# Graph attention and soft mixture of experts on one core: logits kept in SBUF, dispatch and combine weights made beside the expert weights, up and down of a group in turn

## The chip, the cores and the metric

One NeuronCore of a Trainium2 chip runs the whole program. The metric is the device time of one execution in microseconds. All arithmetic around the change is float32.

## What is computed

Two residual blocks over x of 1250 nodes by 768 features: a two-layer graph attention network over 40,000 edges (not touched by the change), then a soft mixture of 64 experts with 16 slots each. With x the layer-normalised nodes, the second block is (cut from the reference):

```python
phi_n = phi * rsqrt(sum(square(phi), axis=0) + EPS_NORM)
logits = einsum('bmd,npd->bmnp', x, phi_n)
D = softmax(logits, axis=1)                    # over the nodes
C = softmax(logits.reshape(bsz, m, n * p), -1) # over the 1024 slots
Xs = einsum('bmd,bmnp->bnpd', x, D)
hdn = _layernorm(Xs, ln_g, ln_b)
hdn = gelu(einsum('bnpd,ndh->bnph', hdn, w1) + b1)
Ys = einsum('bnph,nhd->bnpd', hdn, w2) + b2
Y = einsum('bsd,bms->bmd', Ys.reshape(bsz, n * p, d), C)
```

w1 is 64 x 768 x 1536 and w2 is 64 x 1536 x 768.

## The kernel before

The nodes are 10 tiles (NT) of 125 (NP). The 1024 slots are 8 groups (ST) of 128, one group being 8 experts of 16 slots. The program is written by hand, engine by engine, with semaphores; each engine's order is the order of its code. After the graph network it has these stages.

**Logits** (PE L1545 to L1592, ACT L809 to L843, DVE L1210 to L1248, POOL L587 to L602). For each tile i, DVE centres the nodes (`centred`, L1213), PE transposes them in 6 pieces (`flip_x`, L1548), ACT copies them to SBUF, PE multiplies with the normalised phi (`product`, 12 products of 512 columns, L1556), ACT copies the 1024 logits (`logits`, L819). DVE takes the tile's maximum over the slots (`slot_softmax`, L1219), ACT the exponential with its sum (L824), DVE scales it (L1223): these are the combine weights. PE transposes the logits (`turn_l`, L1563), from which DVE takes maxima over the nodes (`node_max`, L1227), and then the combine weights (`turn_c`, L1570), which ACT copies to CT (L828). POOL keeps copies of nodes (XH2) and logits (L). PE's order in the loop is flips of i+1, `turn_l` of i-1, product i, `turn_c` of i-1. DVE's is `node_max` of i-1, centring of i+2, `slot_softmax` of i.

**Dispatch** (PE L1600 to L1630, ACT L850 to L870, DVE L1257 to L1302). The node maxima of all 1024 slots are put on a diagonal and broadcast by a product with ones (L1594). For each of the 8 groups DVE subtracts them from the logits (`less`, L1260), ACT takes the exponential (L851), PE sums over the nodes (`sums`, 20 products, L1607), DVE divides and takes mean and deviation (`inputs`, L1267 to L1278), PE transposes (`flip`, L1615), DVE applies gain and bias (`gain`, L1283, L1285). After all eight, POOL fills zeros and writes the first group in spaced form for PE (`spaced`, L614).

**Experts** (PE L1650 to L1706, SP L462 to L492). The weights come from DRAM in slots: 4 experts' pieces, 128 partitions x 4 x 1536, as two DMAs, into a ring of three (RG). SP issues a slot's DMAs when PE has used the one three before (`w_used`). A group has 12 slots (USES) of w1 for `up` and 12 of w2 for `down`, 192 in all. `up` is 12 products per slot into three PSUM banks (L1659). Then ACT copies them (L877), PE transposes 12 pieces (`turn_h`, L1670), DVE adds the bias (L1314), ACT applies Gelu (L883). `down` starts with the bias product (L1679) and has 16 products per slot (L1686). DVE copies the results (L1321), PE multiplies them with the group's combine weights (`combine_part`, 20 products, L1647), and DVE adds each onto the output in X2 (`onto`, L1327). POOL copies a group's combine weights out of CT (L618). The order of phases is up 0, up 1, down 0, up 2, down 1 and so on, ending with up 7, down 6, down 7: the group before last and the last follow one another as down, and SP's slots come in that order. The partial products of a group stand beside the slots of a later phase, two per slot from the second on; those of the last group follow the stream, and then come the writes of the output (L496).

The three waits of SP that matter here:

```python
sp.wait_ge(ds_ready, ST)        # before slot 0
sp.wait_ge(xs_psum, ST + 2)     # before slots 1 and 2
sp.wait_ge(ys_ready, g + 1)     # fetch_b2, before the bias of group g, which is issued before w2 of g
```

Of the kernel before, what the change touches and what calls it, by code (L numbers as in the profile page):

```python
# [11 lines left out]
ACT = mybir.ActivationFunctionType  # L12
# [45 lines left out]
NUNIT2 = 2 * NT  # L58
REGROUPED = [[0], [0]]
# [31 lines left out]
def gnn_ffn(nc, x, src, dst, W1, a_src1, a_dst1, b1, W2, a_src2, a_dst2, b2,  # L91
            phi, ln_g, ln_b, w1, fb1, w2, fb2, out):
    with ExitStack() as ctx:
# [63 lines left out]
        SM = WK + 8536  # L157
# [64 lines left out]
        X2 = at(0, NT, D, parts=NP)  # L222
        CT_OFF = 7760
        CT = at(CT_OFF, ST, NODES)
        XH2_OFF = CT_OFF + 10000
        XH2 = at(XH2_OFF, NT, D + 1, parts=NP)
        L_OFF = XH2_OFF + 7690
        L = at(L_OFF, NT, SLOTS, parts=NP)
        PHT_OFF = XH2_OFF + RING * RW
        assert PHT_OFF >= L_OFF + NT * SLOTS  # L230
        PHT = at(PHT_OFF, KD, SLOTS)
        XGT = at(PHT_OFF, KD, SLOTS)
        CM_OFF = PHT_OFF + 6144
        CMB = at(CM_OFF, SLOTS, parts=NP)
        PRE_OFF = CM_OFF + 1024
        GT = at(PRE_OFF, KD, NEXP)
        BT = at(PRE_OFF + 1152, KD, NEXP)
        FB1T = at(PRE_OFF + 384, KH, NEXP)
        FW = PRE_OFF + 1536
        XC = [at(FW + 768 * s, D, parts=NP) for s in range(2)]  # L240
        XCT = [at(FW + 1536 + 750 * s, KD, NP) for s in range(2)]
        XSW = at(FW, D)
        LC = [at(FW + 3040, SLOTS, parts=NP), at(FW + 5988, SLOTS, parts=NP)]
        CC = [at(FW + 4064, SLOTS, parts=NP), at(CM_OFF, SLOTS, parts=NP)]
        DIAG = at(FW + 3040, ST, 128)
        DC = [at(FW + 1536, NT, 128, parts=NP), at(FW + 2816, NT, 128, parts=NP)]
        SM2 = FW + 5088
        assert SM2 + 900 + SLOTS <= SM, (SM2, SM)
        CMX = at(SM2, ST, NT)
        CMN = at(SM2 + 80, ST)  # L250
        ONES = at(SM2 + 230, 128)
        NRM = at(SM2 + 360, KD, PSLOT)
        NRR = at(SM2 + 456, KD, PSLOT)
        RM = [at(SM2 + 580 + s, 1, parts=NP) for s in range(2)]
        RS = [at(SM2 + 582 + s, 1, parts=NP) for s in range(2)]
        RI = [at(SM2 + 584 + s, 1, parts=NP) for s in range(2)]
        CSI = at(SM2 + 555, 1)
        SST = at(SM2 + 556, 2, 6)
        SMV = at(SM2 + 568, 2)
        SSD = at(SM2 + 570, 1)  # L260
        SRD = at(SM2 + 571, 1)
        SQ = [at(FW + KD * 128 * s, KD, 128) for s in range(2)]
        NRP = at(FW + 3584, ST, KD, PSLOT)
        LDP = [at(FW + 2048, D, parts=NEXP), at(FW + 2816, D, parts=NEXP)]
        LDB = at(F_OFF + 2 * NODES, HID, parts=NEXP)
        assert F_OFF + 2 * NODES + HID <= PHT_OFF
        RG = [at(XH2_OFF + RW * (RING - 1 - s), QUAD, HID) for s in range(RING)]

        assert XH2_OFF + RW * (RING - 1) >= L_OFF
        CTC = at(CM_OFF, NODES)  # L270
        XGS = at(FW - 128, KD, QUAD, PADDED)
        HTS = at(FW + 1024, KH, QUAD, PADDED)
        HS = at(FW + 3328, HID)
        HB = at(FW + 4864, KH, 128)
        YS = at(SM + 128, D)
        B2G = at(FW + 6400, D, parts=GE)
        SEL = at(SM + 900, 128, parts=GE)
        assert CM_OFF + NODES <= PRE_OFF + 384 and FW + 7168 <= SM
# [34 lines left out]
        def w1_done(g):  # L313

            return RING + USES if isinstance(g, int) and g == 0 else g * (2 * USES) + RING

        def w2_done(g):
            return RING + 2 * ST * USES if isinstance(g, int) and g == ST - 1 else g * (2 * USES) + (RING + 3 * USES)

# [26 lines left out]
        xc_ready = sem("xc_ready"); xh2_stored = sem("xh2_stored"); xcT_psum = sem("xcT_psum"); xcT_ready = sem("xcT_ready")  # L348
# [16 lines left out]
        def _(sp):  # L365
# [86 lines left out]
            for a, b in ((0, 112), (112, NP)):  # L452
                sp.dma_start(X2[a:b, :, :], x.rearrange("(t p) d -> p t d", p=NP)[a:b, :, :]).then_inc(x_again, 16)
# [35 lines left out]
            with sp.Fori(ST - 1, ST) as t:  # L489
                fetch_b2(t)  # L490
                fetch(w2, t, t * 2 + 1)
# [1243 lines left out]
```

## Time and profile before

| | us |
|---|---|
| median of 3 runs | 2585.76 |
| lowest and highest | 2585.12, 2588.86 |
| the profiled execution, its time | 2586.9 |
| its span, first to last instruction | 2585.2 |
| PE matmul busy | 1821.7 (70%) |
| DVE, ACT, POOL busy | 808.5, 452.7, 375.7 |

The profile lists busy time, idle time before each group of instructions with what ended it (its releaser), and the chain of waits that ended last. A float32 product appears as two records of PE, so 12 products are x24. PEclk is the TensorE clock granted, as a share of 2.4 GHz. Times in the rows are microseconds from the span's start. A busy engine in a stretch where another is the limit costs nothing.

### The profile page before, as it was taken

How to read it: one execution, taken by the hardware profiler on the slowest of the kernel's cores; microseconds unless marked ns; L12 is line 12 of the kernel's file. 1: busy time of each engine (PE TensorE's matmuls, PEld its weight loads, DVE VectorE, ACT ScalarE, POOL GpSimd, SP SyncE). 2: the span in 40 equal slices, each digit the busy share in tenths (PEclk: the TensorE clock that was granted, in tenths of full speed). 3: DMA queues.
4: the chain of work that ended last, by engine and by line, in shares of the span. 5: the costliest groups of instructions: out<-in, count | busy, mean ns of one | idle time of the engine just before them, and what ended most of it. 6: DMA issues, size and time to landing. Idle time of an engine off the chain costs nothing.

```text
span 2585.2 us, 24507 instructions
## 1 busy us (share of the span) xinstructions
PE 1821.7 (70%) x8949; PEld 793.9 (31%) x8949; DVE 808.5 (31%) x1377; ACT 452.7 (18%) x658; POOL 375.7 (15%) x303
## 2 busy tenths in 40 slices
PE   0798477778999898975566666666656666666666
PEld 0454244345656454531111111211211211112112
DVE  4898899994324222430000100101101001001002
ACT  0001687884321132300000000000000000000000
POOL 4000777774230010000000000000000000000000
PEclk9999788888899998987777977877878878778779
DMA  5001012211040000059999999999999999999988
GB/s 113 1 0 54 26 53 61 63 48 34 30 121 1 0 0 0 0 226 425 425 425 425 425 425 425 425 426 426 425 426 426 425 426 426 426 426 425 426 350 327
DMA packets 133931, 647.40 MB, mean 250 GB/s; under 512 B 19142, under 2 KB 22214, under 8 KB 133873
## 3 DMA queue, kind: packets, MB, share of 16 engines
q1 hardware_dynamic: 133873, 646.65, 61.8%
q8 instruction: 33, 0.54, 0.1%
q14 instruction: 25, 0.20, 0.0%
HBM read 638.80 MB, written 3.98 MB: 249 GB/s over the span
## 4 chain that ended last, share of the span: by engine, by line
DMA 43%; PE 32%; DVE 5%; ACT 4%; issue 3%; SPq 1%; POOL 1%; ACTq 0%; DVEq 0%; PEldq 0%
DMA arena<-in_L_ffn_w_dram 42%; PE ps L1686 6%; PE ps L1659 5%; PE ps L1505 5%; PE ps L1607 4%; PE ps L1556 4%; PE ps L1468 3%; PE ps L1428 2%; SPq L477 1%; ACT ps L697 1%; DVE arena L1092 1%; DMA arena<-row_dram 1%; DVE ps L1051 1%; ACT arena L688 1%; PE ps L1457 1%
## 5 line engine op out<-in xcount | busy, mean ns | idle before, releaser
L1686 PE MATMUL ps<-arena 128*32 128x384 f32 x3072 | 411.2, 699 | 271.0 <-DMA arena<-in_L_ffn_w_dram 271.0
L1659 PE MATMUL ps<-arena 128*32 128x512 f32 x2304 | 358.1, 770 | 238.4 <-DMA arena<-in_L_ffn_w_dram 233.3
L1686 PEld LDWEIGHTS ps<-arena 128*32 128x32 f32 x3072 | 118.9, 145 | 556.6 <-DMA arena<-in_L_ffn_w_dram 351.8
L1428 PE MATMUL ps<-arena 125*97 125x313 f32 x640 | 229.4, 505 | 59.8 <-DVE arena L1092 55.7
L1327 DVE TENSOR_TENSOR arena<-ps,arena 125x384 f32<-125x384 f32 x160 | 89.3, 558 | 503.1 <-PE ps L1647 495.2
L552 POOL TENSOR_TENSOR arena<-arena 125x626 f32<-125x626 f32 x160 | 221.6, 1408 | 48.0 <-ACT arena L688 39.3
L1659 PEld LDWEIGHTS ps<-arena 128*32 128x32 f32 x2304 | 78.5, 132 | 487.1 <-DMA arena<-in_L_ffn_w_dram 307.0
L1321 DVE COPY arena<-ps 128x768 f32<-128x768 f32 x8 | 7.7, 959 | 607.4 <-PE ps L1686 607.4
L618 POOL COPY arena<-arena 128x1250 f32 (+1 forms) x8 | 9.8, 1227 | 1217.8 <-PE ps L1647 1217.8
L1428 PEld LDWEIGHTS ps<-arena 125*97 125x97 f32 x640 | 112.8, 191 | 162.9 <-DVE arena L1092 72.9
L1092 DVE SCALAR_TENSOR_TENSOR arena<-ps,arena 125x626 f32<-125x626 f32 x160 | 128.3, 804 | 28.3 <-ACT ps L697 28.3
L697 ACT ACTIVATE ps<-arena 125x626 f32<-125x626 f32 x160 | 124.5, 778 | 58.7 <-DVE arena L1092 45.5
L1505 PE MATMUL ps<-arena 125*125 125x384 f32 (+1 forms) x400 | 130.4, 486 | 0.8 <-ACT arena L720 0.8
L877 ACT COPY arena<-ps 128x1536 f32<-128x1536 f32 x8 | 11.5, 1439 | 677.6 <-PE ps L1659 677.6
L688 ACT ACTIVATE arena<-arena 125x626 f32<-125x626 f32 x160 | 128.2, 803 | 0.0
L1647 PE MATMUL ps<-arena 128*125 128x384 f32 x320 | 124.2, 514 | 1.1 <-DVE arena L1321 1.1
L883 ACT ACTIVATE arena<-arena 128x768 f32<-128x768 f32 x16 | 12.6, 834 | 630.4 <-PE ps L1686 627.9
L1051 DVE SCALAR_TENSOR_TENSOR ps<-arena,ps 125x626 f32<-125x626 bf16 x128 | 111.2, 868 | 2.2
L1607 PE MATMUL ps<-arena 125*128 125x384 f32 (+1 forms) x320 | 106.8, 494 | 4.1 <-ACT arena L851 4.1
L1556 PE MATMUL ps<-arena 128*125 128x512 f32 x240 | 105.6, 597 | 0.0
L1373 PE MATMUL ps<-arena 125*125 125x500 f16 x320 | 79.4, 397 | 23.7 <-DVE arena L980 23.7
L980 DVE TENSOR_SCALAR arena<-arena 125x500 f16<-125x500 f16 x320 | 86.8, 346 | 18.2 <-PE ps L1373 18.1
(198 smaller groups left out, 1565.0 us busy)
## 6 DMA issues: line engine op xcount, KB each, us to landing
arena<-in_L_ffn_w_dram SPq DMA_DIRECT2D x384, 1536.0 KB, 15.6
arena<-in_x_dram SPq DMA_DIRECT2D x2, 3360.0 KB
arena<-al_dram SPq DMA_DIRECT2D x16, 313.0 KB, 3.8
arena<-row_dram SPq DMA_DIRECT2D x16, 312.5 KB, 3.7
arena<-in_L_gnn_W_dram SPq DMA_DIRECT2D x12, 384.0 KB, 5.8
arena<-row_dram SPq DMA_DIRECT2D x16, 273.4 KB, 4.3
out_dram<-arena SPq DMA_DIRECT2D x5, 672.0 KB
arena<-in_L_ffn_phi_dram SPq DMA_DIRECT2D x1, 3072.0 KB, 28.9
```

The lines of the kernel that those rows point to most:

```text
L552: g.tensor_tensor(RL[u % 4], RL[u % 4], R2B[b % 3][0:NP, :], ALU.add).then_inc(summed, 1)
L688: a.activation(RL[u % 4], ADB[b % 2][0:NP, :], ACT.Relu, scale=1 - SLOPE, bias=ALSU[:, k, h:h + 1]).then_inc(upper_ready, 1)
L697: a.activation(XB[u % 2], two(RL[u % 4]), ACT.Exp, bias=ALSL[:, k, h:h + 1]).then_inc(e_ready, 1)
L1051: v.scalar_tensor_tensor(out=MAXB, in0=edges, scalar=al, in1=MAXB, op0=ALU.add, op1=ALU.max).then_inc(max_step, 1)
L1092: v.scalar_tensor_tensor(out=two(PR[u % 3]), in0=XB[u % 2], scalar=1.0, in1=two(CNT3[:, k, base:base + HSP]), op0=ALU.min, op1=ALU.mult).t ...
L1428: last = m.matmul(OUTB[:, f, :], H1[:, k, b % HEADS, :], PR[u % 3][:, HS2 * f:HS2 * f + HS2], start=(k == 0), stop=(k == NT - 1))
L1505: last = m.matmul(ps[0:NP, 4 + 2 * s + f, 0:HALF + f], P2[k][:, NP * i:NP * i + NP], H2[:, k, f * HALF:f * HALF + HALF + f], start=(k == 0 ...
L1556: last = m.matmul(ps[0:NP, 2 + 2 * s + f, :], XCT[s][:, k, :], PHT[:, k, 512 * f:512 * f + 512], start=(k == 0), stop=(k == KD - 1))
L1607: last = m.matmul(ps[:, 2 * p + f, 0:HALF + f], DC[p][:, k, :], XH2[:, k, f * HALF:f * HALF + HALF + f], start=(k == 0), stop=(k == NT - 1))
L1647: m.matmul(ps[0:NP, 5 + n % NPB, 0:HALF], CTC[:, NP * i:NP * i + NP], YS[:, f * HALF:f * HALF + HALF], start=True, stop=True).then_inc(par ...
L1659: last = m.matmul(ps[32 * q:32 * q + 32, j, :], XGS[:, k, q, PSLOT * b:PSLOT * b + 32], RG[slot][:, q, 512 * j:512 * j + 512], start=(u == ...
L1686: last = m.matmul(ps[32 * q:32 * q + 32, 3 + f, 0:HALF], HTS[:, 2 * k + j, q, PSLOT * b:PSLOT * b + 32], RG[slot][:, q, D * j + HALF * f:D ...
```

## The change

- The logits are copied by ACT straight into L and stay there; the slot maxima (negated), sums and their reciprocals are kept per tile. The softmax over slots is no longer scaled, stored and transposed in the logits loop. POOL's copies go. `flip_x` and `product` of PE follow one another as before, but `turn_l` of i-1 now stands behind product i, and DVE's order is maximum of i, centring of i+2, `node_max` of i-1.
- XH2 goes. The sums use X2 itself, with the exponentials scaled by 1/deviation and the deviation kept in a last column (`std_kept`).
- Only group 0's maxima are broadcast ahead of its sums; DVE subtracts them straight from PSUM in two halves. The other seven groups' maxima are broadcast during group 0's statistics.
- Phases are up 0, down 0, up 1, down 1 and so on. The sums of group p+1 stand beside phase p, for p from 0 to 6, two products per slot. The combine weights of a group are made anew from L (subtraction on DVE, exponential on ACT, 10 transposes on PE, copy on ACT) beside phases 7 to 12, 14 and 15, with the group's partial products behind them; the last group's partial products follow the stream. The additions onto X2 carry the reciprocal sum as a factor.
- SP's first three slots wait for the last gather of the graph network; the bias of a group's down is issued without a wait behind the twelve slots of its w1.
- The whole stage, the tail included, is written without loops.

The diff, cut to its core:

```diff
@@ SP @@
+                if n == 0:
+                    sp.wait_ge(o2_psum, NT)
+                elif n >= RING:
+                    sp.wait_ge(w_used, n - RING + 1)
...
-            def fetch_b2(g):
-
-                sp.wait_ge(ys_ready, g + 1)
-                sp.dma_start(B2G, fb2[bass.ds(g * GE, GE), :]).then_inc(b2g_in, 16)
...
+            for n in range(2 * ST * USES):
+                fetch(n)
+                if n % (2 * USES) == USES - 1:
+                    g = n // (2 * USES)
+                    sp.dma_start(B2G, fb2[g * GE:g * GE + GE, :]).then_inc(b2g_in, 16)
@@ ACT @@
+            def logits(i):
                 act.wait_ge(l_psum, i + 1)
+                a.copy(L[:, i, :].rearrange("p (a n) -> p a n", n=512), ps[0:NP, 2 + 2 * (i % 2):4 + 2 * (i % 2), :]).then_inc(l_stored, 1)
...
+            for p in range(2 * ST):
+                if p in TURNED:
+                    combine_out(TURNED[p])
+                if parts_of(p):
+                    combine_exp(TURNED[p] + 1)
+                if p < DEFER:
+                    spread(p + 1)
+                if p % 2 == 0:
+                    hidden(p // 2)
+                if p + 1 < DEFER:
+                    dispatch(p + 2)
+                elif p + 1 == DEFER:
+                    combine_exp(0)
@@ DVE @@
+            v.tensor_copy(X2[:, :, D:D + 1].rearrange("p t o -> p (t o)"), STD).then_inc(std_kept, 1)
...
+            centred(0)
+            centred(1)
+            for i in range(NT):
+                slot_max(i)
+                if i + 2 < NT:
+                    centred(i + 2)
+                if i >= 1:
                     node_max(i - 1)
...
+            for n in range(2):
+                v.tensor_tensor(rows_of(DC, n), rows_of(L, n)[:, :, 0:128], ps[0:NP, 2, 0:128].unsqueeze(1).to_broadcast([NP, HT, 128]),
+                                ALU.subtract).then_inc(d0_ready, 1)
...
+            for p in range(2 * ST):
+                if p < DEFER:
+                    weighed(p + 1)
+                if 1 <= p <= DEFER:
+                    gain(p)
+                if p < DEFER:
+                    inputs(p + 1)
+                if p + 1 < DEFER:
+                    less(p + 2)
+                elif p + 1 == DEFER:
+                    combine_less(0)
+                if parts_of(p):
+                    for n in range(2 * NT):
+                        onto(TURNED[p], n)
+                        if n == NT:
+                            combine_less(TURNED[p] + 1)
+                if p % 2 == 0:
+                    hidden(p // 2)
+                else:
+                    results(p // 2)
@@ PE @@
+            for i in range(1, NT):
+                if i + 1 < NT:
+                    flip_x(i + 1)
+                product(i)
+                turn_l(i - 1)
+            turn_l(NT - 1)
...
+                if u == 0 and 1 <= p <= DEFER:
+                    flip(p)
+                if p < DEFER and 1 <= u <= NT:
+                    if u == 1:
+                        pe.wait_ge(dsc_ready, p + 1)
+                    sums(p + 1, b, u - 1)
+                if u == 1 and p in TURNED:
+                    turn_c(TURNED[p], b)
+                if u >= 2 and parts_of(p):
+                    part(TURNED[p], 2 * u - 4)
+                    part(TURNED[p], 2 * u - 3)
...
+            for g in range(ST):
+                up(g)
+                turn_h(g)
+                down(g)
+            for n in range(2 * NT):
+                part(ST - 1, n)
```

Here DEFER is 7 and TURNED maps phases 7 to 12 to groups 0 to 5, and 14 and 15 to 6 and 7; `parts_of(p)` holds for phases in TURNED but the last.

The order of the instructions on two engines, at the two places that the prediction rests on. First DVE in the logits loop, from one centring to the next. Before (L1213 centring, L1219 and L1220 maximum and negation, L1222 and L1223 reciprocal and scaling, L1227 node maxima of the tile before):

```order
L1227 TENSOR_REDUCE arena<-ps 128x8 [waits lT_psum]
L1213 TENSOR_SCALAR arena<-arena 125x768 [waits xh2_stored,xcT_psum]
L1219 TENSOR_REDUCE arena<-arena 125x1 [waits lc_ready]
L1220 TENSOR_SCALAR arena<-arena 125x1 [waits logit_c]
L1222 RECIPROCAL arena<-arena 125x1 [waits ce_ready]
L1223 TENSOR_SCALAR arena<-arena 125x1024 [waits logit_c]
```

After (L1154 and L1155 maximum and negation, L1150 centring, L1159 node maxima):

```order
L1154 TENSOR_REDUCE arena<-arena 125x1 [waits l_stored]
L1155 TENSOR_SCALAR arena<-arena 125x1 [waits logit_c]
L1150 TENSOR_SCALAR arena<-arena 125x768 [waits xcT_psum]
L1159 TENSOR_REDUCE arena<-ps 128x8 [waits lT_psum]
```

The centring has moved from ahead of the maximum to behind it, and the maximum waits for ACT's copy of the same tile's logits. On PE, one tile of the same loop, before (L1548 flips, L1563 and L1570 transposes of logits and combine weights, L1556 product):

```order
L1548 MATMUL ps<-arena 128x125 [waits xcT_ready,xc_ready]
L1548 MATMUL ps<-arena 128x125 x5
L1563 MATMUL ps<-arena 128x125 [waits cT_stored,lc_ready]
L1563 MATMUL ps<-arena 128x125 x7
L1556 MATMUL ps<-arena 125x512 [waits lc_ready,xcT_ready]
L1556 MATMUL ps<-arena 125x512 x11
L1570 MATMUL ps<-arena 128x125 [waits cc_ready,cm_taken]
L1570 MATMUL ps<-arena 128x125 x7
```

and after (L1497 flips, L1506 product, L1514 transposes of the logits):

```order
L1497 MATMUL ps<-arena 128x125 [waits xcT_ready,xc_ready]
L1497 MATMUL ps<-arena 128x125 x5
L1506 MATMUL ps<-arena 125x512 [waits l_stored,xcT_ready]
L1506 MATMUL ps<-arena 125x512 x11
L1514 MATMUL ps<-arena 128x125 [waits cm_taken,l_stored]
L1514 MATMUL ps<-arena 128x125 x7
```

The second set of transposes is gone, and the first has moved behind the product. Last, PE after the change from the end of up 0 into down 0 (L1611 up, L1623 transposes of the hidden values, L1635 bias product, L1643 down, L1549 flips of group 1, L1534 sums of group 2):

```order
L1611 MATMUL ps<-arena 32x512 [waits w_in2]
L1611 MATMUL ps<-arena 32x512 x11
L1623 MATMUL ps<-arena 128x128 [waits xg_ready,hs_ready]
L1623 MATMUL ps<-arena 128x128 x11
L1635 MATMUL ps<-arena 128x384 [waits sel_ready,b2g_in,xs_taken,h_ready]
L1635 MATMUL ps<-arena 128x384
L1643 MATMUL ps<-arena 32x384 [waits w_in0]
L1643 MATMUL ps<-arena 32x384 x15
L1549 MATMUL ps<-arena 128x128 [waits xs_ready]
L1549 MATMUL ps<-arena 128x128 x5
```

Before, the phase behind `turn_h` of a group was down of the group ahead of it, whose hidden values were ready; now it is down of the same group, which waits for `h_ready`.

## Rows read from the trace of the kernel before

**Rows 1.** The page's slices, 40 equal ones of the span, DMA's busy tenths

```profile
DMA  5001012211040000059999999999999999999988
```

**Rows 2.** Busy time by stretch: us, busy and instructions per engine, PEclk, DMA share, GB/s

```profile
898.00:1005.00 107.00, 101.51 (x358) 53.03 (x357) 30.72 (x46) 30.23 (x46) 13.71 (x15) 1.00 0.00 0
...
1159.00:1583.00 424.00, 259.40 (x1644) 71.18 (x1644) 18.34 (x25) 10.09 (x10) 4.10 (x7) 0.77 1.02 425
```

**Rows 3.** Timeline of the expert stage: start, us, engine, line; idle before and its releaser

```profile
1159.24 4.23 PE L1659 MATMUL ps<-arena 128*32 128x512 f32 x24 [4.68 <-DMA arena<-in_L_ffn_w_dram]
...
1583.56 2.78 PE L1659 MATMUL ps<-arena 128*32 128x512 f32 x24 [1.97 <-DMA arena<-in_L_ffn_w_dram]
...
2463.60 5.35 PE L1686 MATMUL ps<-arena 128*32 128x384 f32 x32 [3.11 <-DMA arena<-in_L_ffn_w_dram]
...
2470.37 21.82 SPq L477 DMA_DIRECT2D arena<-in_L_ffn_w_dram  x10
...
2481.03 5.35 PE L1686 MATMUL ps<-arena 128*32 128x384 f32 x32 [7.38 <-DMA arena<-in_L_ffn_w_dram]
```

**Rows 4.** The chain of waits in order of time: start, us, engine and line

```profile
927.58 10.30 PE ps L1556 x24
...
1018.38 1.50 DVE arena L1260
...
1021.22 28.30 PE ps L1607 x80
...
1118.08 12.92 PE ps L1607 x40
...
1144.78 9.83 PE ps L1659 x72
```

**Rows 5.** Timeline of the logits loop, tile 0, a tile's hand-overs, and tile 9's end

```profile
873.50 11.46 PE L1556 MATMUL ps<-arena 128*125 128x512 f32 x24
...
924.45 1.01 ACT L819 COPY arena<-ps 125x1024 f32<-125x1024 f32 x1 [8.96 <-PE ps L1556]
...
925.10 0.80 PE L1548 MATMUL ps<-arena 125*128 125x125 f32 x6
...
925.49 1.22 DVE L1219 TENSOR_REDUCE arena<-arena 125x1 f32<-125x1024 f32 x1 [8.06 <-ACT arena L819]
...
926.75 0.15 DVE L1220 TENSOR_SCALAR arena<-arena 125x1 f32<-125x1 f32 x1
...
930.18 0.67 DVE L1213 TENSOR_SCALAR arena<-arena 125x768 f32 x1
...
1005.01 1.02 PE L1570 MATMUL ps<-arena 125*128 125x125 f32 x8
```

**Rows 6.** Timeline from the last group's statistics to its flips

```profile
1133.56 0.16 DVE L1267 RECIPROCAL arena<-ps 128x1 f32<-128x1 f32 x1
...
1138.12 1.54 PE L1615 MATMUL ps<-arena 128*128 128x128 f32 x6 [6.46 <-DVE arena L1278]
```

**Rows 7.** Timeline at the end of up 0 and at the start of the last down

```profile
1219.74 4.48 PE L1659 MATMUL ps<-arena 128*32 128x512 f32 x24 [2.37 <-DMA arena<-in_L_ffn_w_dram]
...
1229.54 1.57 ACT L883 ACTIVATE arena<-arena 128x768 f32<-128x768 f32 x2 [2.51 <-DVE arena L1314]
...
2471.83 1.82 PE L1679 MATMUL ps<-arena 8*128 8x384 f32 x4 [2.88 <-DMA arena<-in_L_ffn_b_dram]
```

**Rows 8.** DMA queues from 1160 to 1584: packets, MB, share

```profile
q8 instruction: 11, 0.18, 0.1%
```

**Rows 9.** All DMA queues with traffic from 1584 to 2460

```profile
q1 hardware_dynamic: 64529, 372.83, 101.6%
```

**Rows 10.** Timeline of the tail, and a group of the page with a fused addition

```profile
2562.84 2.79 PE L1686 MATMUL ps<-arena 128*32 128x384 f32 x32 [3.04 <-DMA arena<-in_L_ffn_w_dram]
...
2566.71 13.18 PE L1647 MATMUL ps<-arena 128*125 128x384 f32 x40 [1.08 <-DVE arena L1321]
...
L1092 DVE SCALAR_TENSOR_TENSOR arena<-ps,arena 125x626 f32<-125x626 f32 x160 | 128.3, 804 | 28.3 <-ACT ps L697 28.3
```

More of the change, by code:

```diff
@@ L247, in gnn_ffn @@
[L247 to L258, printed above, removed]
@@ L277, in gnn_ffn @@
+        RI = at(SM + 680, NT, parts=NP)
         SEL = at(SM + 900, 128, parts=GE)
-        assert CM_OFF + NODES <= PRE_OFF + 384 and FW + 7168 <= SM
         def half(hf):
@@ L1288, in body3 @@
-            def body3(t, a, more):
-                c.enter(t, 2 * 7)
-                for s in range(2):
-                    if more:
-                        less(a + (s + 2), s)
-                    inputs(a + s, s)
-                    gain(a + s, s)
-            dve.wait_ge(par_stored, 1)
-            less(0, 0)
-            less(1, 1)
-            c = Chain(dve, input_c)
-            with dve.Fori(0, ST // 2 - 1) as t:
-                body3(t, t * 2, True)
-            c.leave(ST // 2 - 1)
@@ new lines, in _ @@
+            gain(0)
+            dve.wait_ge(cmb_stored, 1)
+            less(1)
+            dve.wait_ge(ri_ready, 1)
+            for p in range(2 * ST):
[14 more added lines that the diff above has]
+                            combine_less(TURNED[p] + 1)
+                if p % 2 == 0:
+                    hidden(p // 2)
+                else:
+                    results(p // 2)
@@ L1650, in up @@
-            def up(g, phase, beside=None):
-                pe.wait_ge(xgs_ready, g * SUB + SUB)
-                pe.wait_ge(hs_ready, g + 1)
+            flip_x(0)
+            flip_x(1)
+            product(0)
+            for i in range(1, NT):
[4 more added lines that the diff above has]
+            turn_l(NT - 1)
+            pe.wait_ge(diag0_ready, 1)
+            pe.wait_ge(ones_ready, 1)
+            m.matmul(ps[0:NP, 2, 0:128], ONES[:, 0:NP], DIAG[:, 0, :], start=True, stop=True).then_inc(cm0_psum, 1)
@@ new lines, in _, with sums @@
+            pe.wait_ge(std_kept, 1)
+            def sums(s, b, k):
+                for f in range(2):
+                    last = m.matmul(ps[:, b + f, 0:HALF + f], DC[:, k, :], X2[:, k, f * HALF:f * HALF + HALF + f], start=(k == 0), stop=(k == NT - 1))
+                if k == NT - 1:
+                    last.then_inc(xs_psum, 1)
+            for k in range(NT):
+                pe.wait_ge(d0_scaled, k // HT + 1)
+                sums(0, 0, k)
+            pe.wait_ge(diag_ready, 1)
+            for f in range(2):
+                last = m.matmul(ps[0:NP, 3 + f, :], ONES[:, 0:NP], DIAG.rearrange("p a b -> p (a b)")[:, 512 * f:512 * f + 512], start=True, stop=True)
@@ new lines, in part @@
+            def part(e, n):
+                q = 2 * NT * e + n
+                if n == 0:
+                    pe.wait_ge(ctc_ready, e + 1)
+                    pe.wait_ge(ys_ready, e + 1)
+                if q >= NPB:
+                    pe.wait_ge(part_added, q - NPB + 1)
+                i, f = n // 2, n % 2
+                m.matmul(ps[0:NP, 5 + q % NPB, 0:HALF], CTC[:, NP * i:NP * i + NP], YS[e % 4][:, f * HALF:f * HALF + HALF],
+                         start=True, stop=True).then_inc(part_psum, 1)
```

609 lines of the change are left out of this document (249 added, 360 removed).

## Prediction

> **What bounds the kernel now.** I read the page's slices first: from the 19th slice to the last but two the DMA row stands at 9 [rows 1]. The busy time by stretch says the same of the expert stage: 425 GB/s, with PE busy 259 of 424 us [rows 2]. That stage is bound by its weights, which come through a ring of three slots. PE's timeline there shows a burst per slot and idle time that a weight DMA ends; from the slot at 1583.56 to the one at 2463.60 are 119 slots, 7.395 us each [rows 3]. So work given to PE, DVE or ACT there is free as long as each slot is freed in time; what counts is when the stream starts and whether it stops. Ahead of it DMA is nearly idle, and the chain of waits is PE: the products of the logits (10.30 us a tile) and 110 us of dispatch sums, until the first up product at 1144.78 [rows 4].
>
> The profiled execution took 2586.9 us with a span of 2585.2; the runs' median is 2585.76. I sum differences against the span and take them off the median.
>
> **The change, part by part.**
>
> *1. The logits loop: +9.3.* From the end of product 0 (873.50 + 11.46 = 884.96) to the end of product 9 (1005.01) are 120.05 us, 13.34 a tile [rows 5]. The change drops the second 8 transposes (1.02 us), POOL's copies, ACT's copy of the combine weights and DVE's scaling. That alone would give 10.30 + 0.80 of flips + 1.02 of transposes = 12.12. But it also turns DVE's order round: the centring of tile i+2 now stands behind the maximum of tile i, and PE's next flips stand right behind product i and one set of transposes. So PE waits for copy, maximum and centring. From a product's end: 0.20 to the copy, 1.01 copy, 0.03, 1.22 maximum, 0.04, 0.15 negation, 0.04, 0.67 centring, 0.08, 0.80 flips [rows 5]: 4.24 us, with the 1.02 of transposes inside, and 10.30 of product: 14.54. This holds for products 1 to 8; product 9 has only transposes ahead of it (11.32). 8 x 14.54 + 11.32 = 127.6, so +7.6. One more copy of ten columns ahead of the loop: +0.2, an estimate from the 0.15 of the negation.
> TensorE's clock is an unknown with 2.4 us of idle time per tile. Lower bound 0: the stage ran at a granted 1.00 [rows 2]. Upper bound: product 0, which followed idle time, took 11.46 instead of 10.30 [rows 4, 5], and with the flips slowed as well that is 1.9 a tile, +15. The gap is a quarter of that case's work, nearer the first row: I take +1.5.
> The Trainium skill (TensorE: Matmul & The Clock Gate, section HAM oscillation) tells of kernels whose bursts are parted by waits and each begin at the lower clock. By it this term would stand at its upper end, rival B.
>
> *2. From the last product to the first sums: -6.3.* Before, 16.2 us (1005.01 to 1021.22) [rows 4, 5]. Now only group 0's maxima are broadcast, and DVE reads them from PSUM. Counted from the product's end: maximum of tile 9 done at +2.65; node maxima of tiles 8 and 9 (1.2 each) with PE's transposes (1.1) between, +6.25; last reduction, scaling of 128 columns and one product, about 0.4 each, +7.4. Differences of 640 elements, by the 1.50 for 1280 [rows 4] 0.82 twice; exponential about 0.74 (the copy of 1024 took 1.01 [rows 5]); scaling by 1/deviation 0.82; halves overlap, so the sums start at about +9.95. Bounds 2 us either way.
>
> *3. Seven of eight groups of sums leave this stage: -94.4.* They were 1021.22 to 1131.0, 109.8 us. One group is 12.92, and the first two took 28.30, 2.46 over, as PE came out of idle time [rows 4]: 15.4 stay.
>
> *4. From the sums to the first up product: -5.4.* Before 13.8 us (1131.0 to 1144.78) [rows 4]: DVE was still busy with the group before until 1133.56, then 4.56 of statistics, 1.54 of flips, and 5.1 of gain, POOL's fills and spacing [rows 6]. Now DVE is free, POOL's fills are done ahead, and DVE's second gain step writes the spaced form itself: 4.6 + 1.55 + 1.0 for the gain (768 elements at the rate of the 1.50 row) + 1.2 for two halves = 8.4. Bounds 2 us either way. The three prefetched slots are in by then; their issue now waits only for the last gather.
>
> The first up product moves by 9.3 - 6.3 - 94.4 - 5.4 = -96.8, to 1048.
>
> *5. The stream: -2.0.* The fourth slot landed 14.5 us after the first up product [rows 3, 4]; it waits for the first to be used, which stays.
> Beside the weights PE gets 7 x 12.92 of sums (1.3 per slot), the flips, 10 transposes per group for the combine weights, and the partial products as before. A slot is 2.8 to 5.35, with 1.3 to 2.6 beside it: below 7.39 on average. DVE was busy 18 and ACT 10 of 424 us there [rows 2]. Cost 0, hidden under DMA; if that cover went it would be 7 x 12.92.
> New is that down needs its own group's hidden values at once. From up's end (1219.74 + 4.48) over copy, transposes, bias and Gelu to 1231.11 are 6.9 us; then 1.82 for the bias product [rows 7] and up to 5.35 for the slot [rows 3]. From the landing of up's last slot, down's first slot is free at 4.5 + 6.9 + 1.8 + 5.35 = +18.5. The queue has work until 3 x 7.39 = +22.2, and a fresh issue needs 1.7 (1159.24 less 1144.78, 5.35 and 7.39) to 3.3 (2481.03 less 2470.37 and 7.39) before it counts [rows 3], so the limit is +18.9 to +20.5. It fits barely. Bounds 0 and 8 x 2; nearer the first: +3.
> At the last turn the stream used to stop: the last group's bias waited for the results of the group before, and with it the twelve last slots. Landings 2463.60 and 2481.03 are 17.43 apart instead of 7.39 [rows 3]. This wait goes: -10.0.
> PE's program, unrolled, is fetched all through the stream. Before, 11 fetches of 16 KB fell on the first 57 slots and none on the next 119 [rows 8, 9]; the 57 took 424.3 (1159.24 to 1583.56) against 421.5 at 7.395, 0.25 per fetch. Some 12,400 instructions for PE in the stream, counted in the code, are 48 fetches at the 4 slots per fetch seen, 37 more. Bounds: by bytes, 0.6 MB at 425 GB/s, +1.5; if each held up the same one of 16 engines (16 KB at 26.6 GB/s, 0.62), +23; at 0.25, +9. I take +5.
> The Trainium skill (Runtime: NRT & Kernel Launch, section Instruction fetch mechanics) says that 16 KB blocks are fetched ahead, mostly hidden. By it this term would be 0 and the sum 5 lower.
>
> *6. The tail: 0.* From the last landing (2562.84) to the end are 22.3 us: the slot, a copy, 13.18 for twenty partial products, the writes [rows 10]. The additions get a factor; DVE's fused form took 804 ns for 626 elements [rows 10], so about 0.55 for 384, below PE's 0.66 each.
>
> Sum: -96.8 + 3 - 10.0 + 5 = -98.8. 2585.76 - 98.8 = **2487** (span 2486.4).
>
> **The rivals.**
> A. *The logits loop does not wait.* Then 9 x 12.12 instead of 127.6, and no clock loss: 20 less, **2467**. Against it: nothing else is left for PE to do there. 5%.
> B. *The gaps drop the clock in each tile*: +15 instead of +1.5, **2500**. For it: the 11.46. 13%.
> C. *The stream stops a little at each turn, or the fetches always hit one engine*: +13 or +18, **2500 to 2505**, both 2518. For it: a margin of 0.4 to 2 us. Against it: 11 fetches cost 2.8 us together. 12%.
> D. *PE becomes the bound, slower than before.* If TensorE stays at its lower clock, a group needs 24 x 5.35 for slots, 17.5 x 2.64 beside them, 8.6 for the turn, 1.2 for the results' copy, 1.6 + 2.6 + 1.8 for flips, combine transposes and bias, and some 2 of hand-overs: 192 against 177.5 of DMA. 14.8 x 8 = 118: **2605**. It decides from 13 us more per group on. Against it: a granted 0.77 in the stream [rows 2]. 3%.
> E. *The change does less than it says*: sums beside the weights held up by their exponentials and statistics on ACT and DVE. A group has 88 us for some 12 us of such work; no chance beyond C's.
>
> **How the numbers follow.** My forecast has 67%. Low end: clock and turns at 0, fetches by bytes, and 4 to 6 from parts 2 and 4, some 13 less, and a part of A: 2472. High end: B, and C in part: 2510. Faster by over 0.2% (5.2 us, about what a measurement of this kernel can tell from no change): all but D, 96%; within: 1%; slower: 3%.
>
> **What would show it.** First up product near 1048; products in the logits 14.5 us apart, with PE waiting for the centring; one group of sums ahead of it; slots 7.4 apart with no 17 us gap; last landing near 2464, and 22 us of tail. A DMA share below 1 at each up-to-down turn would speak for C, products of 11 us for B, 12.1 us tiles for A, slots that PE starts without waiting for a DMA for D. A first up product off by over 6 us, or slots slower than 7.45 on average, would make the sum wrong.

## The result, and the profile after

The change took the kernel from 2587.31 us (median of 4 runs, 2585.12 to 2590.07) to **2519.38 us** (median of 4, 2516.80 to 2520.51): ratio 0.9736, 95% interval 0.9719 to 0.9752. That is faster, as forecast, but 32 us above the forecast and above the high end of its range. The profiled execution had a span of 2518.8 us, against 2486.4 in the sum.

From the page of the kernel after, the slices of DMA, the second queue, and the group of the fused additions in the expert stage and its tail:

```profile
DMA  5001111121140210299999999999999999999997
...
q8 instruction: 67, 1.10, 0.2%
...
L1258 DVE SCALAR_TENSOR_TENSOR arena<-ps,arena 125x384 f32<-125x384 f32 x160 | 98.8, 618 | 521.5 <-PE ps L1571 519.3
```

The 9s now begin at the 18th slice and not at the 19th [rows 1]: its fourth slot lands 92 us earlier, and from there it is DMA as before. The busy times by stretch (us, then each engine's busy time and instructions as PE, PEld, DVE, ACT, POOL, then PEclk, DMA share, GB/s) hold the surprise in their last column:

```profile
898.00:1005.00 107.00, 91.06 (x271) 44.01 (x270) 21.49 (x28) 22.34 (x36) 0.00 (x0) 0.95 0.00 0
1164.00:1584.00 420.00, 286.35 (x1812) 94.44 (x1812) 41.23 (x59) 25.01 (x26) 1.91 (x4) 0.85 1.01 415
```

In the same part of the stream the kernel before moved 425 GB/s at a DMA share of 1.02 [rows 2]. The queue is as full as it was (1.01 against 1.02), and carries 2% less.

The chain of waits (start, us, engine and line), from product 0 of the logits to the first up product:

```profile
874.79 12.27 PE ps L1506 x24
...
917.37 1.02 ACT arena L756
918.41 1.23 DVE arena L1154
920.46 0.86 PE ps L1497 x6
921.32 10.32 PE ps L1506 x24
...
994.50 12.00 PE ps L1506 x24
...
1007.35 10.32 PE ps L1506 x24
...
1028.09 15.22 PE ps L1534 x40
...
1050.44 8.13 PE ps L1611 x48
```

Copy, maximum and flips stand in the chain one behind another in every tile: the loop waits as the forecast said. One group of sums (15.22 us, forty products) is left of the eight [rows 4], and the first up product is at 1050.44 instead of 1144.78.

The timeline of the kernel after (start, us, engine, line, and in brackets the idle time before and what ended it), at the fourth slot, at the turn from up 1 to down 1, at two neighbouring slots near the end, and at the last landing:

```profile
1067.34 3.64 PE L1611 MATMUL ps<-arena 128*32 128x512 f32 x16 [3.07 <-DMA arena<-in_L_ffn_w_dram]
...
1315.08 1.44 ACT L801 COPY arena<-ps 128x1536 f32<-128x1536 f32 x1 [6.22 <-PE ps L1611]
1316.57 1.70 PE L1623 MATMUL ps<-arena 128*128 128x128 f32 x12 [1.56 <-ACT arena L801]
1318.32 1.76 DVE L1246 TENSOR_TENSOR arena<-ps,arena 128x1536 f32<-128x1536 f32 x1 [7.14 <-PE ps L1623]
1320.11 1.57 ACT L805 ACTIVATE arena<-arena 128x768 f32<-128x768 f32 x2 [2.29 <-DVE arena L1246]
1321.73 2.38 PE L1635 MATMUL ps<-arena 8*128 8x384 f32 x4 [3.46 <-ACT arena L805]
1324.04 5.29 PE L1643 MATMUL ps<-arena 128*32 128x384 f32 x32
...
2427.31 2.79 PE L1643 MATMUL ps<-arena 128*32 128x384 f32 x32 [1.16 <-DMA arena<-in_L_ffn_w_dram]
...
2434.84 4.48 PE L1643 MATMUL ps<-arena 128*32 128x384 f32 x32 [4.75 <-DMA arena<-in_L_ffn_w_dram]
...
2495.20 4.11 PE L1643 MATMUL ps<-arena 128*32 128x384 f32 x32 [2.18 <-DMA arena<-in_L_ffn_w_dram]
2500.41 13.14 PE L1571 MATMUL ps<-arena 128*125 128x384 f32 x40 [1.11 <-issue]
```

Slots that a weight DMA starts are 7.53 us apart (2427.31 to 2434.84); the median over the stream is 7.55, where before it was 7.39. From 1067.34 to 2495.20 are 188 slots in 1427.9 us. Before, the same 188 took 1403.6 (1159.24 to 2562.84) [rows 3, 10], with 10 us in the one stop that the change was to remove. So the miss can be split by the rows:

| stretch | forecast | measured | over |
|---|---|---|---|
| start to first up product | 1048 | 1050.44 | 2.4 |
| first up product to fourth landing | 14.5 | 16.9 | 2.4 |
| 188 slots (1403.6 - 2.0 forecast) | 1401.6 | 1427.9 | 26.3 |
| last landing to end | 22.3 | 23.6 | 1.3 |

The sum is 32.4. At 0.155 us a slot (7.55 less 7.395) the 188 slots give 29.1, more than the whole 26.3. What the stream has beyond 188 such slots is 8.5 us (1427.9 less 1419.4), and the forecast had allowed 11.3 for it (1401.6 less 188 x 7.395). So there is no new wait beyond what the forecast allowed: each slot lasts longer. The question was why.

### The profile page after: what moved, and what is told of

The parts are those of the page before. It is cut to its first block, busy times and chain, and to the rows that moved or that the text cites. A ratio compares the mean times of both kernels' runs of the same rounds, so it can differ in the third digit from the quotient of the medians.

```text
span 2518.8 us, 22862 instructions
## 1 busy us (share of the span) xinstructions
PE 1796.5 (71%) x8951; PEld 784.8 (31%) x8951; DVE 833.6 (33%) x1378; ACT 480.3 (19%) x687; POOL 348.7 (14%) x272
## 4 chain that ended last, share of the span: by engine, by line
DMA 46%; PE 27%; DVE 6%; ACT 4%; issue 4%; SPq 1%; POOL 0%; DVEq 0%; ACTq 0%
DMA arena<-in_L_ffn_w_dram 45%; PE ps L1643 5%; PE ps L1456 5%; PE ps L1611 5%; PE ps L1506 4%; PE ps L1419 3%; ACT ps L638 1%; DVE arena L1028 1%; DVE ps L987 1%; PE ps L1379 1%; SPq L460 1%; ACT arena L629 1%; PE ps L1534 1%; PE ps L1408 1%; DMA arena<-row_dram 1%
## 5 line engine op out<-in xcount | busy, mean ns | idle before, releaser
L1611 PE MATMUL ps<-arena 128*32 128x512 f32 x2304 | 358.4, 769 | 234.8 <-DMA arena<-in_L_ffn_w_dram 232.7
L1643 PE MATMUL ps<-arena 128*32 128x384 f32 x3072 | 353.6, 616 | 206.6 <-DMA arena<-in_L_ffn_w_dram 206.6
L1258 DVE SCALAR_TENSOR_TENSOR arena<-ps,arena 125x384 f32<-125x384 f32 x160 | 98.8, 618 | 521.5 <-PE ps L1571 519.3
L1643 PEld LDWEIGHTS ps<-arena 128*32 128x32 f32 x3072 | 107.6, 131 | 436.0 <-DMA arena<-in_L_ffn_w_dram 257.4
L1611 PEld LDWEIGHTS ps<-arena 128*32 128x32 f32 x2304 | 78.7, 130 | 461.4 <-DMA arena<-in_L_ffn_w_dram 259.0
L569 POOL COPY arena<-arena 128x384 f32<-128x384 f32 x14 | 7.2, 546 | 1199.6 <-PE ps L1611 1071.0
L1534 PE MATMUL ps<-arena 125*128 125x384 f32 (+1 forms) x320 | 127.1, 524 | 2.6 <-DVE arena L1185 2.6
L1506 PE MATMUL ps<-arena 128*125 128x512 f32 x240 | 111.7, 625 | 0.0
L1456 PEld LDWEIGHTS ps<-arena 125*125 125x125 f32 x400 | 74.3, 187 | 54.3 <-ACT arena L661 1.4
```

Source lines behind the costliest of these rows:

```text
L1456: last = m.matmul(ps[0:NP, 4 + 2 * s + f, 0:HALF + f], P2[k][:, NP * i:NP * i + NP], H2[:, k, f * HALF:f * HALF + HALF + f], start=(k == 0 ...
L1506: last = m.matmul(ps[0:NP, 2 + 2 * (i % 2) + f, :], XCT[i % 2][:, k, :], PHT[:, k, 512 * f:512 * f + 512], start=(k == 0), stop=(k == KD - 1))
L1534: last = m.matmul(ps[:, b + f, 0:HALF + f], DC[:, k, :], X2[:, k, f * HALF:f * HALF + HALF + f], start=(k == 0), stop=(k == NT - 1))
L1611: last = m.matmul(ps[32 * q:32 * q + 32, j, :], XGS[:, k, q, PSLOT * b:PSLOT * b + 32], RG[slot][:, q, 512 * j:512 * j + 512], start=(u == ...
L1643: last = m.matmul(ps[32 * q:32 * q + 32, 3 + f, 0:HALF], HTS[:, 2 * k + j, q, PSLOT * b:PSLOT * b + 32], RG[slot][:, q, D * j + HALF * f:D ...
```

## Experiments

Each version was timed against the kernel before. "Slot" is the time between two landings that end PE's wait. The two theories at the start: (1) the ring of weight slots moved, and its place sets the rate; (2) the work now beside the weights (the sums, the exponentials and transposes for the combine weights, the fetches of PE's program) takes bandwidth or slows the release of slots.

**Ring moved by 64 bytes.** The arena is the one tensor in SBUF that all buffers are cut from. In it the ring began at byte 71040 (word 17760; a word has 4 bytes) before and at 71744 (word 17936) after. The changed kernel lays the ring out behind L, so its start follows from L's size.

```diff
-        SM = WK + 8583
+        SM = WK + 8599
...
-        RG_OFF = L_OFF + NT * SLOTS
+        RG_OFF = L_OFF + NT * SLOTS + 16
```

> The changed kernel with the ring of weights (and all behind it) moved by 16 words, so that its rows start on a multiple of 128 bytes again, as they did before (byte 71040 of a partition before, 71744 after the change, 71808 here). Theory 1, the place of the ring's rows in a partition makes each weight DMA slower: slots are 7.40 us apart instead of 7.55, and the time falls by some 28 us, to about 2491. Rival 2, the sums and combine weights made beside the weights take SBUF bandwidth from the DMA: slots stay 7.55 apart, 2519. Rival 3, fetching the unrolled program takes it: also 7.55 and 2519.

Measured: 2491.89 us, ratio 0.9632 (0.9609 to 0.9656), slots of 7.39. Busy times by stretch, of this kernel:

```profile
1500.00:2300.00 800.00, 536.30 (x3553) 180.41 (x3555) 112.05 (x161) 44.10 (x45) 3.83 (x8) 0.87 1.01 424
```

The work beside the weights is unchanged and the rate is back at 424 GB/s. 64 bytes are worth 27.5 us. Its 188 slots took 1399.0, against 1401.6 in the forecast: with the ring at its old place, modulo 256 bytes, the stream costs no more than the forecast said. That is 8.8 over 188 x 7.395. Intervals across the turns were 2.3 us longer in all than as many plain ones, and the other 6.5 may be the fetches of PE's program, 47 blocks of 16 KB in the stream (0.14 each). That split is an estimate, but the traces support it: slots in which no fetch falls last the median, and those in which one falls last 0.12 us more in the changed kernel's trace (42 of them) and 0.25 us more in this one (39).

**The kernel before, its ring moved.** The same, from the other side; the combine weights and all that stands behind them, the ring included, move by 64 bytes to the front:

```diff
-        CT_OFF = 7760
+        CT_OFF = 7744
```

> The kernel before, with everything from the combine weights on (and so the ring) moved by 16 words the other way, so that its rows start 64 bytes past a multiple of 128. Theory 1: slots go from 7.39 to 7.55 us apart, 188 x 0.16 = 30 us more, about 2617. Rivals 2 and 3: nothing that slows the DMA was added, 2587.

Measured: 2615.8 us, ratio 1.0118 (1.0095 to 1.0141). Timeline and busy times of this kernel:

```profile
1872.61 4.43 PE L1686 MATMUL ps<-arena 128*32 128x384 f32 x32 [4.76 <-DMA arena<-in_L_ffn_w_dram]
1880.18 5.34 PE L1686 MATMUL ps<-arena 128*32 128x384 f32 x32 [3.14 <-DMA arena<-in_L_ffn_w_dram]
1887.75 2.79 PE L1686 MATMUL ps<-arena 128*32 128x384 f32 x32 [2.22 <-DMA arena<-in_L_ffn_w_dram]
...
1583.00:2463.00 880.00, 546.98 (x3520) 163.24 (x3524) 69.34 (x110) 15.06 (x15) 9.96 (x13) 0.81 1.02 417
```

Slots of 7.57 in these lines (7.55 in the median of the stream), with none of the change's work beside them. Theory 2 is out as the cause of the slower slots.

**Only what lies behind the ring moved.** The first edit moved the ring and the buffers behind it. Here the ring stays, and the buffers behind it move by 64 bytes:

```diff
-        PHT_OFF = RG_OFF + RING * RW
+        PHT_OFF = RG_OFF + RING * RW + 16
```

> The changed kernel with the ring where the change has it and everything behind it moved by 16 words. Theory 1 is about the ring's own rows: nothing changes, 7.55 us a slot, 2519. Rival: it was the operands of PE, DVE or ACT behind the ring, which moved along in the runs so far, that got in the DMA's way: 7.40 and 2491.

Measured: 2520.88 us, ratio 0.9748 (0.9731 to 0.9764), slots of 7.55. Busy times of this kernel:

```profile
1500.00:2300.00 800.00, 531.79 (x3470) 177.83 (x3474) 111.10 (x160) 46.56 (x48) 3.83 (x8) 0.86 1.01 414
```

It is the ring's own rows. That the DMA writes them more slowly, and not that PE reads them more slowly, is in the traces too: PE's products of one slot take 2.8 us in the quickest case with either kind of ring, while the packets of 6144 bytes take 234.0 ns on average in the kernel before and 239.2 in the changed one.

**Which positions are good?** The two good ones, 71040 and 71808, are multiples of 128, and 71744 and 70976 are not. So the first rule was a start at a multiple of 128. Byte 72192 is one, and a multiple of 512 as well:

```diff
-        RG_OFF = L_OFF + NT * SLOTS
+        RG_OFF = L_OFF + NT * SLOTS + 112
```

> The changed kernel with the ring moved by 112 words, to byte 72192, a multiple of 512. If a multiple of 128 is all that counts, slots are 7.39 apart as with 128, 2491. If larger units count too (the ring at 71808 and the one before at 71040 are both no multiple of 256), slots come faster than 7.39 and the time is below 2480.

Measured: 2514.61 us, ratio 0.9717 (0.9701 to 0.9733), slots of 7.53: hardly a gain. Busy times of this kernel:

```profile
1500.00:2300.00 800.00, 527.34 (x3473) 176.72 (x3472) 111.10 (x160) 44.48 (x46) 3.83 (x8) 0.87 1.01 415
```

**The theory of multiples of 128 fell.** The same line with `+ 8` (byte 71776) asks whether 32 bytes matter.

> The changed kernel with the ring moved by 8 words, to byte 71776, an odd multiple of 32. If a row's first and last pieces cost by how many 64-byte units they touch, this is slower than the change itself: over 7.6 us a slot, over 2525. If anything off a multiple of 128 costs the same, 7.55 and 2519.

Measured: 2520.81 us, ratio 0.9742 (0.9726 to 0.9758), slots of 7.57. Busy times of this kernel:

```profile
1500.00:2300.00 800.00, 537.17 (x3455) 178.68 (x3458) 111.09 (x160) 43.73 (x45) 3.84 (x8) 0.85 1.01 414
```

The good places known, 71040 and 71808, are 768 bytes apart, three times 256, and none of the others is a multiple of 256 from them. A unit of 256 bytes, with an origin 128 off the arena's, was the next theory. Two places separate it from others: `+ 80` (byte 72064, 256 behind 71808) and `+ 48` (71936, 128 behind it). In the kernels with `+ 112`, `+ 80` and `+ 48` one small constant (SEL) also stands 800 bytes nearer to the others than in the changed kernel; as one of the three is good and two are not, it does not set the rate.

> The ring at byte 72064 of the arena, 256 past the fast 71808. The run with 72192, a multiple of 512, was slow (7.53 us a slot), so a multiple of 128 does not suffice. 71040 and 71808 are fast and 768 apart. If the unit is 256 bytes with the arena itself starting 128 past such a boundary, 72064 is fast: 7.39 a slot, 2491. If only 768 apart counts (a pattern of the ring's 24,576-byte slots), it is slow, 7.55 and 2519.

> The ring at byte 71936, 128 past the fast 71808 and 256 short of the slow 72192. With a unit of 256 bytes it is slow like 72192: 7.53 us a slot and 2515. If a unit of 128 counts and 72192 was slow for another reason (a third slot too close to what lies behind it), it is fast: 7.39 and 2491.

Measured: 2490.44 us, ratio 0.9636 (0.9609 to 0.9662), and 2520.87 us, ratio 0.9750 (0.9733 to 0.9766). Busy times of the first, then of the second:

```profile
1500.00:2300.00 800.00, 540.16 (x3522) 180.16 (x3525) 110.57 (x160) 41.74 (x43) 4.61 (x8) 0.86 1.01 423
```

```profile
1500.00:2300.00 800.00, 535.43 (x3481) 179.13 (x3480) 112.86 (x161) 47.51 (x49) 3.83 (x8) 0.86 1.01 416
```

All eight positions fit (slots in the median of the stream):

| ring at byte | past a good place, modulo 256 | slot, us |
|---|---|---|
| 71040, 71808, 72064 | 0 | 7.39 |
| 71936, 72192 | 128 | 7.53 |
| 71744, 70976 | 192 | 7.55 |
| 71776 | 224 | 7.57 |

**Centring ahead of the maximum.** The order that part 1 blamed for PE's waits is turned back:

```diff
             for i in range(NT):
-                slot_max(i)
                 if i + 2 < NT:
                     centred(i + 2)
+                slot_max(i)
```

> The changed kernel with DVE's centring of tile i+2 ahead of the maximum of tile i in the logits loop. If PE's wait there is DVE's order alone: nine tiles of some 12.2 us instead of 130.6 us in all from the end of product 0 to the end of product 9, and products of 12.0 us (lower clock) become 10.3, so the first up product comes 20 to 21 us earlier and the time is about 2499; the stream stays at 7.55 us a slot. Rival: PE then waits for ACT (its copies of flips and logits share one queue), and a tile takes 13 us or more, so that under 12 us are won.

Measured: 2491.58 us, ratio 0.9638 (0.9616 to 0.9660). The chain of waits of this kernel:

```profile
905.89 10.30 PE ps L1506 x24
916.19 0.86 PE ps L1514 x8
917.05 0.64 PE ps L1497 x6
917.69 10.30 PE ps L1506 x24
...
1020.37 6.81 PE ps L1611 x48
```

Tiles are 11.80 us apart (905.89 to 917.69), nothing but PE is in the chain, and each product takes 10.30. From the end of product 0 to the end of product 9 are 104.7 us against 130.6, 25.9 less where 20 to 21 were expected. The gain in the median is 27.8. PE's wait in the loop was DVE's order alone, and the rival, a wait for ACT that leaves a tile at 13 us or more, is out.

**Both repairs together.** The ring moved by 64 bytes and the centring ahead of the maximum, in one kernel:

> The changed kernel with both edits, the ring's rows on a multiple of 128 bytes and the centring ahead of the maximum. If the two costs are independent (28 us in the stream, 26 us in the logits loop), the time is about 2465, the fastest so far. If the earlier start only moves where the stream waits, it stays near 2491.

Measured: **2463.75 us**, ratio 0.9516 (0.9498 to 0.9533), faster than both kernels; 55.6 us under the changed one, where the two gains alone add to 55.3. They add up within what the runs can tell, and this is the version to keep.

**The stop at the last turn.** The kernel before without the wait that part 5 gave 10.0 us: the bias of the last group's down is issued unconditionally (its buffer is free by then, since the group before has used it), and SP's last pass is written out so that the slot behind it waits only for its own use.

```diff
-                    if isinstance(phase, int) and u == 0:
+                    if isinstance(phase, int) and phase == 0 and u == 0:
...
-                    elif isinstance(phase, int) and u < RING:
+                    elif isinstance(phase, int) and phase == 0 and u < RING:
...
-                sp.wait_ge(ys_ready, g + 1)
+                if not isinstance(g, int):
+                    sp.wait_ge(ys_ready, g + 1)
...
-            with sp.Fori(ST - 1, ST) as t:
-                fetch_b2(t)
-                fetch(w2, t, t * 2 + 1)
+            fetch_b2(ST - 1)
+            fetch(w2, ST - 1, 2 * ST - 1)
```

> The kernel before, without SP's wait for the results ahead of the last group's bias and without SP's loop of one pass around that group. If the 17.4 us between two landings at the last turn come from this wait, they become 7.4 and the time falls by 10 us, to 2577. Rival: down 7 could not have used its slots earlier, as down 6 ends late, and the gap only moves: under 3 us.

Measured: 2574.31 us, ratio 0.9958 (0.9943 to 0.9973). Timeline of this kernel at that turn:

```profile
2463.39 4.09 PE L1686 MATMUL ps<-arena 128*32 128x384 f32 x32 [3.03 <-DMA arena<-in_L_ffn_w_dram]
2469.19 1.55 PE L1679 MATMUL ps<-arena 8*128 8x384 f32 x4 [1.70 <-ACT arena L883]
2470.88 2.79 PE L1686 MATMUL ps<-arena 128*32 128x384 f32 x32
...
2478.27 5.18 PE L1686 MATMUL ps<-arena 128*32 128x384 f32 x32 [4.60 <-DMA arena<-in_L_ffn_w_dram]
```

The 17.43 us between two landings [rows 3] are gone (two slots in 14.88), and the last landing is at 2552.17, 10.7 earlier than in the trace of before. The medians are 13.0 apart, the ratio stands for 7 to 15 us. The edit drops SP's wait and its loop of one pass at once; the trace of before speaks for the wait, as SP issued the bias at 2470.00, right behind DVE's copy of the results of the group before (2469.02 and 0.96 us).

**Sums issued twice.** The kernel with both repairs, each product of the sums of groups 1 to 7 issued a second time into the same accumulation, some 90 us more for PE; the ratio of the two halves is formed from doubled sums, so the quotient is the same.

```diff
+                    if s:
+                        m.matmul(ps[:, b + f, 0:HALF + f], DC[:, k, :], X2[:, k, f * HALF:f * HALF + HALF + f], start=(k == 0), stop=False)
...
-                    last = m.matmul(ps[:, b + f, 0:HALF + f], DC[:, k, :], X2[:, k, f * HALF:f * HALF + HALF + f], start=(k == 0), stop=(k == NT - 1))
+                    last = m.matmul(ps[:, b + f, 0:HALF + f], DC[:, k, :], X2[:, k, f * HALF:f * HALF + HALF + f], start=(s == 0 and k == 0), stop=(k == NT - 1))
```

> The kernel with both edits, each product of the sums of groups 1 to 7 issued twice (numerator and denominator double, the quotient stays): 140 products of 0.65 us, 90 us more of PE beside the weights of phases 0 to 6. If this work is hidden under the weights' DMA, the time stays at 2464 within 3 us, but for a few us where a phase ends late. If PE has no room left there, phases of 88.7 us grow: 35 to 90 us more, 2500 to 2555.

Measured: 2470.03 us, ratio 0.9557 (0.9541 to 0.9573); 6.3 us over the kernel without them, while the last landing moved by only 0.8 (2442.05 to 2442.86) between the two traces. Busy times by stretch:

```profile
1100.00:1500.00 400.00, 303.89 (x1948) 120.77 (x1950) 48.62 (x65) 33.10 (x32) 3.97 (x6) 0.94 1.02 424
```

PE is busy 76% of the time and the rate stays at 424 GB/s. Nearly all of 90 us is hidden. The expectation of 2464 within 3 us missed by 3. Whether the 6.3 are all of the edit or partly of two separate measurements can't be told from these runs: the two traces are 1.8 apart, and the four runs without the doubled sums lie between 2458.94 and 2467.76.

**The first three slots issued late.** In the changed kernel they wait only for the graph network's last gather. Here they wait until the first group's inputs are there:

```diff
-                    sp.wait_ge(o2_psum, NT)
+                    sp.wait_ge(xs_psum, 1)
```

> The changed kernel with SP's first slot waiting for group 0's sums instead of for the last gather. The first three slots then start 22 us before the first up product less the sums' end, about 7 us before it, and take 22 us plus 2: PE gets slot 0 some 3 us late, slots 1 and 2 as they land, and the fourth follows at once in the queue. The stream's end moves by what the early issue was worth: 3 slots of 7.55 less the some 9 us of overlap, about 5 to 10 us, to 2524 to 2530. Rival: the early issue is worth nothing, as the fourth slot waits for the first to be used anyway: 2519.

Measured: 2533.04 us, ratio 0.9800 (0.9784 to 0.9816), 13.7 over the changed kernel. The timeline of this kernel:

```profile
1044.79 37.37 SPq L460 DMA_DIRECT2D arena<-in_L_ffn_w_dram  x14
...
1055.44 5.35 PE L1611 MATMUL ps<-arena 128*32 128x512 f32 x24 [5.65 <-DMA arena<-in_L_ffn_w_dram]
```

The first slot is issued at 1044.79 and PE waits for it until 1055.44; the last landing is at 2508.41, 13.2 later than in the changed kernel. So the early issue is worth more than the 5 to 10 expected. The traces divide it. The first up product is 5.0 later (1055.44 against 1050.44; about 1.5 of it is where the logits begin in this trace). The fourth slot lands 23.0 after it (1078.43) instead of 16.9, another 6.1, since slots 1 and 2 are still to be moved then and are otherwise in SBUF. The last 2.1 fell in the 188 slots.

## Why the prediction was right in direction and wrong in size

*What bounds it: right.* The expert stage is the stream of weights; work on PE beside it is free as far as these runs show. Sums of seven groups went there and 94.6 us left the path (109.8 to 15.2; forecast 94.4). The doubled sums show the reserve.

*Part 1, the logits: mechanism right, the clock's term mis-sized.* Forecast 127.6 + 1.5, measured 130.6. Tiles take 14.29 us (917.37 to 931.66, copy to copy) instead of 14.54, since product and hand-overs overlap a little; three of nine products took 12.0 at a granted 0.95 over the stretch, instead of 10.32. The clock costs about 5 us (three times 1.69), not 1.5; the shorter hand-over pays 2 of it back. A product that the lower clock touched lost 1.69, more than the 1.16 that the upper bound was made of; and that 1.16 compared two views (the timeline's 11.46 with the chain's 10.30; the chain has 11.27 for product 0). The Trainium skill (TensorE: Matmul & The Clock Gate, section HAM oscillation) tells of kernels whose bursts are parted by waits and all begin at the lower clock; here, with 2.3 us of idle time before the flips of each tile, a third of the products took longer. So what rival B named does occur, but in three tiles of nine and at 5 us, not 15. Rival A is refuted by the chain; with the order turned back it is what happens, at 11.80 us a tile, and then it gives 25.9 us between the ends of the products, not 20.

*Parts 2 to 4: right within 1.3 us each, in one trace.* Product 9's end to the sums 10.4 (forecast 9.95), the sums 15.2 (15.4), the sums' end to the first up product 7.1 (8.4). The first up product was 2.4 late. Between the traces of the changed kernel and its versions, product 0 begins anywhere from 869.44 (centring ahead) to 878.86 (ring moved by 64 bytes), in work that the edits don't touch and for a reason that stays open; in the changed kernel it is 874.79. So no part of 1 or 2 us is shown there, and that 1048 was met within 2.4 is partly luck.

*Part 5, the stream: **this step failed**.* The prediction took 7.395 us a slot from the trace of before and carried it over unchanged. It was a property of the ring's position as well. The diff moved the ring in the line `RG_OFF = L_OFF + NT * SLOTS`, and the forecast had no term for it: 188 x 0.155 = 29 us, of 32.4 missed; moving the ring by 64 bytes gives 27.5 back. The other terms held: the stop's 10.0 measured 10.7 in the kernel before; turns were put at 3 and cost 2.3 in the trace with the ring moved; fetches were put at 5 on top of what stood, and turns and fetches together measured 5.5 against 8 (8.8 in the kernel with the ring moved, less the 3.3 that the stream of before has over 188 x 7.395 and its stop). Rival C (stream stopping at turns) is thereby small; that its figure for both causes together, 2518, stands next to the measured time is chance. The margin of 0.4 to 2 us was read too wide. Gelu was done and the bias product started at 1321.73, 6.7 us after up's end, against 6.9 in the forecast; but up's last slot took 5.35 and the bias product 2.4, so that down's first slot was free 19.7 us after the landing of up's last (1309.67 to 1329.33), not 18.5. That lies inside the limit of 18.9 to 20.5, and the turn cost 0.8 us (31.0 us for four slots). The Trainium skill (Runtime: NRT & Kernel Launch, section Instruction fetch mechanics) has fetches mostly hidden; by the two traces above a slot with a fetch is 0.12 to 0.25 us longer, which agrees with "mostly" and not with zero.

*The fourth slot*: 16.9 instead of 14.5 after the first up product. SP's next issue, which waits for slot 0 to be used, in the timelines of the kernel before and then after:

```profile
1149.48 6.03 SPq L477 DMA_DIRECT2D arena<-in_L_ffn_w_dram  x6
```

```profile
1055.85 7.87 SPq L460 DMA_DIRECT2D arena<-in_L_ffn_w_dram  x6
```

It is 4.7 us behind the first up product before and 5.4 after, so a slower slot 0 is 0.7 of the 2.4; the other 1.7 lie between the issue and the landing (9.8 and 11.5), and why stays open. The forecast had put slot 0 at 5.35 in the kernel before and so made a fresh issue 1.7 us before it counts; with the 4.7 of the timeline it is 2.4. *The tail*: 1.3 over, as the last slot took 4.11 and not 2.79; the additions took 618 ns with their factor against PE's 657 for each product (13.14 over 20), so they stay below PE, as said.

*Rival D is refuted*: at 76% busy and a granted 0.94 PE does not bound the stream. *E did not occur*: in the stream no wait of PE's stands ahead of the sums; its waits for ACT are those ahead of the bias product, eight of at most 3.5 us, and of the hidden values' transposes, four of at most 1.6.

The condition written at the end of the forecast, slots slower than 7.45 on average, is what went against it (1427.9 / 188 = 7.595; the kernel before, without its stop, has 7.41 by the same division).

## What to carry to other kernels

A rate read from a DMA-bound trace holds for the addresses it was read at: when an edit moves a buffer, look at where the rows of the large transfers start, and try pads of 64, 128 and 192 bytes early; each costs a line. Price each line of a layout like a line of code. And when work is moved under a bound engine, look at the loop it was taken from: here the order of two DVE operations took 26 us, a quarter of the 94.6 that the move of the sums brought.

## What the runs showed of the hardware

The rate of weight DMAs with rows of 6144 bytes into SBUF depends on the start of the rows, modulo 256 bytes: 422 to 426 GB/s at three places, 414 to 417 at five others. By the slots it costs 1.9% at 128 bytes past a good place, 2.2% at 192 and 2.4% at 224. A packet of 6144 bytes took 234.0 to 234.9 ns on average at the good places and 238.8 to 240.2 at the others. The good places lie at 128 modulo 256 from the arena's start; the address of the arena itself was not read, so that the true addresses are multiples of 256 is inferred and not shown. The Trainium skill (DMA: Bandwidth & Descriptors, section How a descriptor splits into AXI transactions) says that a descriptor is split at boundaries of 256 bytes, and that bytes ahead of an unaligned start are fetched unused and still cost beats of 32. Here it is the place written to that moves; if it is charged alike, by that page an estimate for a row of 192 beats is 4 more at 128 (2.1%), 6 more at 192 (3.1%) and 7 more at 224 (3.6%). The unit of 256 and the first figure agree with the runs; the growth with the offset is much smaller in them (1.9, 2.2 and 2.4%). Whether it is the extra transaction or the beats that cost is open.
